# Attention of a decoder layer: a new order of tasks on four engines, the normalised output in two places, a weight conversion in thirds

**Trace summary.** The page is one execution under the profiler, slowest core; times in us unless marked ns, Lnnn a source line. Parts: engine busy times, 40 slices in busy tenths (PEclk is TensorE's granted clock), DMA queues, the critical chain, the costliest instruction groups (busy, mean ns, idle before and its releaser), DMA issues. The chain is left out here.

```text
span 1497.7 us, 47409 instructions
## 1 busy us (share of the span) xinstructions
PE 1299.9 (87%) x16821; PEld 1078.5 (72%) x16821; DVE 1083.6 (72%) x3112; ACT 923.6 (62%) x2287; POOL 724.8 (48%) x974
## 2 busy tenths in 40 slices
PE   4789999999999999999999998755899999999930
PEld 2577788788778878878887887632688888888820
DVE  4778888888888888888888888658455555555537
ACT  3656787787777777777777766514344444444426
POOL 3245556655664664565566544420244444334326
PEclk9999999999999999999999999985999999999975
DMA  9654757667668667767677665029332354332335
GB/s 239 108 92 99 168 146 165 158 175 155 147 168 175 141 152 191 152 146 200 137 161 163 157 114 106 18 97 419 97 79 73 78 165 92 76 77 71 74 143 204
DMA packets 292448, 208.95 MB, mean 140 GB/s; under 512 B 218782, under 2 KB 249630, under 8 KB 289792
## 3 DMA queue, kind: packets, MB, share of 16 engines
q1 hardware_dynamic: 278784, 180.87, 50.7%
q0 software_dynamic: 7136, 18.76, 4.3%
q10 hardware_dynamic: 6304, 6.29, 1.4%
HBM read 93.79 MB, written 65.93 MB: 107 GB/s over the span
## 5 line engine op out<-in xcount | busy, mean ns | idle before, releaser
L1753 PE MATMUL ps_e<-xt,wres 128*128 128x128 f16 x3408 | 343.2, 220 | 6.1 <-DMA xt<-xg 5.1
L1753 PEld LDWEIGHTS ps_e<-xt,wres 128*128 x3408 | 285.4, 98 | 78.1 <-issue 6.9
L1817 ACT ACTIVATE act_g<-ps_e,b 128x128 f32<-128x128 f32 x568 | 162.2, 368 | 208.3 <-PE ps_e L1753 206.2
L1760 PE MATMUL ps_e<-wres,g_hi 128*128 x568 | 214.5, 379 | 0.8 <-DVE g_lo L1840 0.8
L753 ACT ACTIVATE probs<-st_k,nmax 128x128 f32<-128x128 f32 (+1 forms) x512 | 199.9, 448 | 2.2 <-DVE nmax L983 1.9
L1720 POOL DMA_INDIRECT z_scr<-e_y,dst_i x71 | 85.1, 1198 | 210.2 <-DVE e_y L1831 207.0
L983 DVE CUSTOM_DVE_ANT_0 st_k<-ps,causal 128x128 f32<-128x128 f32 (+1 forms) x512 | 160.6, 351 | 28.6 <-PE ps L452 28.6
L760 ACT ACTIVATE pt_hi<-ps 128x384 f16<-128x384 f32 x256 | 125.0, 488 | 55.4 <-PE ps L460 29.9
L1762 PE MATMUL ps_e<-wres,g_lo 128*128 x568 | 154.8, 273 | 0.0
L460 PE MATMUL ps<-ident,probs 128*128 128x128 f32 x768 | 131.2, 280 | 24.5 <-ACT probs L753 19.5
L988 DVE TENSOR_TENSOR pt_lo<-ps,pt_hi 128x384 f16<-128x384 f32 x256 | 141.3, 552 | 6.1 <-ACT pt_hi L760 2.7
(11 more groups left out here) (285 smaller groups left out, 4042.2 us busy)
## 6 DMA issues: line engine op xcount, KB each, us to landing
k_pair<-k_pair SPq DMA_DIRECT2D x96, 256.0 KB, 6.5
st_p<-in_moe_w SPq DMA_DIRECT2D x24, 768.0 KB, 6.4
w_scr<-st_p SPq DMA_DIRECT2D x24, 768.0 KB, 4.2
wres<-w_scr SPq DMA_DIRECT2D x18, 1024.0 KB, 22.8
v_scr<-v_tok SPq DMA_DIRECT2D x32, 512.0 KB, 5.3
v_pos<-v_scr SPq DMA_DIRECT2D x64, 256.0 KB, 5.8
q_st<-st_q SPq DMA_DIRECT2D x64, 128.0 KB, 2.8
z_scr<-zero SPq DMA_DIRECT2D x32, 256.0 KB, 6.6
```

The lines of the kernel that those rows point to most:

```text
L1753: last = mm(out, w(c * FF + f * P, b, P), xt[:, t % X_BUFS, a, c], start=(m == 0), stop=(m == 5))
L1760: mm(out[:, 0:2 * D], g_hi[:, t % G_BUFS, f], w(KC * FF + f * D, 0, 2 * D), start=(f == 0), stop=False, skip_group_check=True)
L1817: nc.scalar.activation(act_g[:, k % 2, f], ps[:, 3 + 2 * (k % 2) + f // 4, (f % 4) * P:(f % 4 + 1) * P], ACT.Gelu, bias=bias[:, f:f + 1], ...
```

**Old kernel.**

- median of 3 executions: 1499.05 us (1498.46 to 1501.37)
- profiled execution: own time, and span of its trace: 1499.4 us, 1497.7 us
- PE, DVE, ACT, POOL busy over the span: 87%, 72%, 62%, 48%
- attention, 300 to 400 us: PE, DVE, ACT, POOL busy: 93.84, 83.85, 78.21, 56.29 us
- start, 0 to 75 us and 75 to 150 us: PE busy: 42.40 us, 68.36 us
- granted TensorE clock, 300 to 400 us: 1.00
- projection weights (`st_p`), from issue to landing: 14.9 us

**Computes.**

```python
x = layernorm(x + attn(x, Wq, Wk, Wv, proj_w, proj_b))          # q, k, v reshaped to (16, 16, 256, 64), causal softmax
x = layernorm(x + xattn(x, ctx_1024, ctx_1024, mask, w_q, w_k, w_v, w_o))
x = layernorm(x + ffn(x, Wr, W1, b1, W2, b2, fw1, fb1, fw2, fb2))  # top 2 of 8 experts, capacity 1280, fallback
```

**Change tried.** The first attention's normalised output `o_norm` is held in two places, used in turn, and the wait for POOL looks one pair further back. ACT's conversion of a piece of expert weights is cut into thirds that stand apart in its list, and POOL waits for each third alone. The lists of tasks of PE, ACT, DVE and POOL are put in another order; part of the difference is only that a step begins elsewhere in the same cycle (POOL's by two steps). The work done is the same.

```diff
-    o_norm = sb("o_norm", [P, 4, HS], F32)
+    o_norm = sb("o_norm", [P, 2, 4, HS], F32)
...
         def normalise(t, g):
...
-            if since(t, 1) or g > 1:
-                dve.wait_ge(s_o_lo, pair)
-            nc.vector.tensor_tensor(o_norm[:], o[:, :, 1:1 + HS],
+            if since(t, 1) or g > 3:
+                dve.wait_ge(s_o_lo, pair - 1)
+            nc.vector.tensor_tensor(o_norm[:, pair % 2], o[:, :, 1:1 + HS],
...
-        def piece(n):
-            act.wait_ge(s_w_in, 16 * (n + 1))
-            act.wait_ge(s_w_out, 16 * (n + 1))
-            nc.scalar.activation(piece_pair[:, :, 0], piece_[:].rearrange("p (b n) -> p b n", n=WBLOCK), ACT.Copy, scale=WP_UP).then_inc(s_w_hi, 1)
-            act.wait_ge(s_w_hi, 2 * n + 1)
-            nc.scalar.activation(piece_[:], piece_[:], ACT.Copy, scale=WP_UP).then_inc(s_w_hi, 1)
+        def piece_high(n, c):
+            if c == 0:
+                act.wait_ge(s_w_in, 16 * (n + 1))
+                act.wait_ge(s_w_out, 16 * (n + 1))
+            part = PIECE // WBLOCK // 3
+            at = slice(c * part, (c + 1) * part)
+            nc.scalar.activation(piece_pair[:, at, 0], piece_[:].rearrange("p (b n) -> p b n", n=WBLOCK)[:, at], ACT.Copy, scale=WP_UP).then_inc(s_w_hi, 1)
+
+        def piece_up(n, c):
+            at = slice(c * PIECE // 3, (c + 1) * PIECE // 3)
+            act.wait_ge(s_w_hi, 6 * n + 2 * c + 1)
+            nc.scalar.activation(piece_[:, at], piece_[:, at], ACT.Copy, scale=WP_UP).then_inc(s_w_hi, 1)
```

PE's list, in the middle of a step, and the end of the step before and its start:

```diff
             if has(s):
                 scores(s, 5)
                 turn_probs(s, 3)
+                pv(s, 2)
+            if has(s - 2):
+                stage_d(s - 2, 3)
             if has(s - 1):
                 stage_c(s - 1, 4)
...
                 scores(s, 6)
             if has(s - 2):
                 stage_d(s - 2, 4)
-            if has(s):
-                pv(s, 2)
-                pv(s, 3)
             if has(s + 2):
                 fill(s + 2, 0)
             if has(s):
+                pv(s, 3)
                 turn_probs(s, 5)
                 scores(s, 7)
...
         def step(s):
+            if has(s + 1):
+                fill(s + 1, 1)
+            if has(s - 1):
+                turn_probs(s - 1, 7)
+            if has(s + 1):
+                fill(s + 1, 2)
+            if has(s):
+                scores(s, 0)
+            if has(s - 1):
+                pv(s - 1, 6)
+                pv(s - 1, 7)
...
```

ACT's list, in the middle of a step:

```diff
+            if s == -1:
+                late_split(0)
+                late_split(1)
             if has(s + 1):
                 hi(s + 1, 5)
-            if has(s - 1):
-                stage_c(s - 1, 3)
             if has(s - 2):
                 stage_d(s - 2, 3)
             if has(s):
-                pt(s, 3)
-                if s == 0:
-                    late_split(3)
-                exps(s, 4)
                 exps(s, 5)
-                o_high(s, 1)
                 pt(s, 4)
-                if s == 0:
-                    late_split(4)
+            if s == 0:
+                late_split(7)
+            if has(s):
+                exps(s, 6)
             if has(s - 1):
                 exp2(s - 1, 0)
...
```

More of the change, by code:

```diff
@@ L221, in run @@
     def run(step, once={}):
-        for s in range(-4, TILES + 4):
+        for s in range(-6, TILES + 6):
             if s in once:
@@ L620, in step @@
         def step(s):
-            if has(s):
-                turn_probs(s, 0)
+            if has(s + 1):
[4 more added lines that the diff above has]
+                fill(s + 1, 2)
+            if has(s):
+                scores(s, 0)
[3 more added lines that the diff above has]
+            if has(s - 2):
+                if s - 1 != TILES:
+                    pv2(s - 2, 0)
+            if has(s):
+                scores(s, 1)
+            if has(s - 2):
+                stage_c(s - 2, 7)
+                if s - 1 == TILES:
+                    pv2(s - 2, 0)
+            if has(s + 1):
+                fill(s + 1, 3)
+            if has(s):
                 scores(s, 2)
@@ L625, in step @@
                 stage_c(s - 1, 0)
+            if has(s):
+                turn_probs(s, 0)
+                scores(s, 3)
             if has(s - 2):
                 pv2(s - 2, 1)
-            if has(s):
-                scores(s, 3)
             if has(s - 1):
                 stage_c(s - 1, 1)
-            if has(s):
-                pv(s, 0)
+            if has(s - 2):
+                stage_d(s - 2, 1)
             if has(s - 1):
                 value_rows(s - 1, 0)
-            if has(s - 2):
-                stage_d(s - 2, 1)
             if has(s):
+                turn_probs(s, 1)
                 scores(s, 4)
-                turn_probs(s, 1)
+            if has(s + 1):
+                fill(s + 1, 4)
             if has(s - 1):
                 value_rows(s - 1, 1)
-            if has(s + 1):
-                fill(s + 1, 4)
             if has(s - 2):
@@ L647, in step @@
             if has(s):
+                pv(s, 0)
                 turn_probs(s, 2)
+            if s == -1:
+                causal_mask()
+            if has(s):
+                pv(s, 1)
             if has(s - 1):
                 stage_c(s - 1, 2)
-            if has(s):
-                pv(s, 1)
             if has(s + 1):
@@ L656, in step @@
                 stage_c(s - 1, 3)
-            if has(s - 2):
-                stage_d(s - 2, 3)
             if has(s):
@@ L683, in step @@
                 turn_probs(s, 6)
-            if has(s + 2):
-                fill(s + 2, 1)
+                pv(s, 5)
             if has(s - 1):
@@ L713, in causal_mask @@
             mm(c7[:, 0:P], ident_big, causal16, start=True, stop=True).then_inc(s_const, 1)
-        run(step, {-1: causal_mask})
+        run(step)
     @block.scalar
@@ L767, in o_high @@
                 act.wait_ge(s_ot, 2 * (t - 1))
-            nc.scalar.activation(o_st[:, p, 2 * (g - 1):2 * (g + 1), 0], o_norm[:], ACT.Copy).then_inc(s_o_hi, 1)
+            nc.scalar.activation(o_st[:, p, 2 * (g - 1):2 * (g + 1), 0], o_norm[:, pair % 2], ACT.Copy).then_inc(s_o_hi, 1)
         def exp2(t, cc):
@@ L825, in stage_d @@
                 nc.scalar.activation(x2_t.rearrange("p c t -> p (c t)"), c7[:, 0:D], ACT.Copy).then_inc(s_x2tc, 1)
-        def piece(n):
-            act.wait_ge(s_w_in, 16 * (n + 1))
-            act.wait_ge(s_w_out, 16 * (n + 1))
-            nc.scalar.activation(piece_pair[:, :, 0], piece_[:].rearrange("p (b n) -> p b n", n=WBLOCK), ACT.Copy, scale=WP_UP).then_inc(s_w_hi, 1)
-            act.wait_ge(s_w_hi, 2 * n + 1)
-            nc.scalar.activation(piece_[:], piece_[:], ACT.Copy, scale=WP_UP).then_inc(s_w_hi, 1)
-        def step(s):
+        def piece_high(n, c):
[9 more added lines that the diff above has]
+            nc.scalar.activation(piece_[:, at], piece_[:, at], ACT.Copy, scale=WP_UP).then_inc(s_w_hi, 1)
+        def step(s):
+            if has(s - 1):
+                exps(s - 1, 7)
+                o_high(s - 1, 3)
+            if s == 0:
+                late_split(2)
+            if has(s - 1):
+                pt(s - 1, 7)
+            if has(s + 1):
+                hi(s + 1, 1)
+            if s == 0:
+                late_split(3)
+            if has(s - 1):
+                o_high(s - 1, 5)
+            if has(s + 1):
+                hi(s + 1, 2)
+            if has(s - 2):
+                if s - 1 != TILES:
+                    exp2(s - 2, 1)
+            if has(s - 1):
+                o_high(s - 1, 7)
+            if has(s - 2):
+                stage_c(s - 2, 7)
             if has(s):
-                pt(s, 0)
-                if s == 0:
-                    late_split(0)
+                exps(s, 0)
+            if 0 <= s - 4 < PIECES:
+                piece_high(s - 4, 0)
             if has(s + 1):
@@ L842, in step @@
                 stage_c(s - 1, 0)
+            if 0 <= s - 4 < PIECES:
+                piece_up(s - 4, 0)
+                piece_high(s - 4, 1)
+            if has(s):
+                pt(s, 0)
+            if 0 <= s - 4 < PIECES:
+                piece_up(s - 4, 1)
+            if has(s):
+                exps(s, 1)
+            if has(s - 1):
+                stage_c(s - 1, 1)
             if has(s):
                 exps(s, 2)
[L845 to L850, removed]
             if has(s - 2):
@@ L854, in step @@
                 pt(s, 1)
-                if s == 0:
-                    late_split(1)
+            if has(s - 1):
+                value_rows(s - 1, 0)
+            if s == 0:
+                late_split(4)
+            if s == -1:
+                causal_mask()
+            if has(s):
+                exps(s, 3)
+            if 0 <= s - 4 < PIECES:
+                piece_high(s - 4, 2)
             if has(s - 1):
                 value_rows(s - 1, 1)
+            if 0 <= s - 4 < PIECES:
+                piece_up(s - 4, 2)
+            if has(s):
+                pt(s, 2)
+            if has(s - 1):
```

(189 more changed lines are left out.)

**Outcome.** The kernel now needs 2.6% less time.

The changed kernel takes 1461.22 us (median of 4 executions, 1455.44 to 1462.25) against 1498.76 us for the kernel before: a ratio of 0.9738, 95% interval 0.971 to 0.9766, about 37.5 us less by the medians. The execution that was profiled took 1455.44 us, 44.0 us less than the profiled one before (1499.4 us), so the traces have to account for 44 us. It is the fastest of the four; the others took 1461.0 to 1462.3 us, and where they lose the 6 us no trace shows.

The account below looks back on a forecast made before the run. PE, busy 93.84 of 100 us in steady attention, was taken to set the pace. 1499 - 20 (waits) + 1 (start) = 1480 us, or 1479 with some drained pipeline back; range 1460 to 1499 us.

Parts of the forecast that it names:

- That PE sets the pace: Attention part: PE is busy 93.84 of 100 us, no other engine above 84; only PE's waits and pipeline draining can be won.
- The steady term: Attention steps: three repeated PE waits, 29.8 us; two thirds won, 20 us, and perhaps a few microseconds of drained pipeline.
- The wait for the exponential of group 4: PE's transpose of the probabilities waits 0.5 us nearly every step for ACT, 15.8 us; `pv(s, 2)` now fills the hole.
- The wait for the low half of the second attention's query: PE's `stage_c` 4 waits for `q_lo`, 5.5 us; the products `pv(s, 2)` now stand ahead of it, so it should shrink.
- The second place takes away the wait for the normalised output: PE's 8.5 us wait for `o_norm` goes back to DVE waiting for POOL to read the single buffer; a second removes that.
- Nothing counted for the second attention's exponential: PE's 7.7 us wait hangs on POOL's `shift` and now stands behind `exps(s, 6)` on ACT; no gain counted.
- New short waits on the thirds and on the maxima: The new order opens short waits on ACT's conversion thirds and groups 2 and 3's maxima, so only two thirds are taken.
- One microsecond lost at the start: At the start `late_split(0)` delays the last query copy some 3 us; less work in step 0 returns two; 1 us charged.
- The way to the other side: PE waits once more in each of 32 steps, 0.9 us each, 29 us against 20 won: about 1508 us; slower 0.15.

**Why the prediction had the direction right and the size wrong.**

The prediction: 1479 us, 20 us less, from two thirds of 29.8 us of three repeated PE waits, with 1 us back from a drained pipeline and 1 us charged at the start. Measured: 1461.22 us, 37.5 us less, and 44.0 us between the two profiled executions.

The main cause is that PE's new list and the new lists of ACT, DVE and POOL fit one another, with two data changes that remove the waits they would run into. Over 25 steady steps of equal work this took 26.2 us out of 724.6. Neither part does it alone: with the data changes alone the kernel took 1496.34 us, with PE's list put back 1535.56 us, with PE's list alone new 1566.49 us, and with the new lists without the data changes 1606.23 us. Which of the lists of ACT, DVE and POOL are needed stays open.

The step that failed is the size of two terms. Of the 24 us that the profiled gain has over the forecast, 13.4 us lie at the start, forecast as 1 us lost and measured as 12.4 us won, and 10.8 us in the 30 steady steps, forecast as 21 us and measured as 31.8 us. (The profiled execution is 5.8 us below the median; by the medians the forecast misses 17.5 us, and no trace splits those.)

- **That PE sets the pace, and that only what it waits can be won, with the draining around it.** Right. Over the 25 steps PE's idle time falls by 19.3 us and its busy time by 6.9 us, which together are the 26.2 us.
- **The steady term: two thirds of three waits, and 1 us of drained pipeline.** Mis-sized in the second part. For 25 steps two thirds of the three waits (13.6, 6.8 and 4.5 us) would be 16.6 us; the listed waits fell by 13.1 us (36.7 to 23.6). Another 13.1 us came from what the wait view does not list: 6.9 us of busy time for the same matmuls and 6.2 us of unlisted idle time. What lies around the waits was worth as much as the waits, not 1 us. That it is drained pipeline is how we read the rows; no run tests it alone.
- **The wait for the exponential of group 4, filled by the products of group 2 (15.8 us).** The wait is gone, for the most part not through this task. Put back alone it cost 4.5 us, and the hole was again 0.54 us wide, but ended by DVE's low half. With PE's list alone new, where the products already stand in the hole, PE still waited 25.1 us in 24 steps for ACT's exponentials: that wait went only when the other lists moved as well.
- **The wait for the low half of the second attention's query (5.5 us), filled by the same products.** Gone from the steady steps, and not through them: with the products put back it is 0.3 us in all.
- **The second place takes away the wait for the normalised output (8.5 us), so that time is won.** The wait went, the time did not: with both data changes and the old lists the kernel took 1496.34 us (ratio 0.9985) and 25 steady steps took 724.6 us, as before. The next wait, for the second attention's exponential, grew from 7.0 to 15.3 us. Waits were added up that lie one behind the other in a step.
- **Nothing counted for the second attention's exponential (7.7 us).** Wrong: it is gone from PE's waits in the trace after. The lists of the other engines took it away: with PE's list put back to the old order it is absent too, and with PE's list alone new it is 12.5 us in 24 steps.
- **New short waits on the thirds and on the maxima.** Half right: each step has two new ones, but for DVE's low half (15.9 us in 25 steps) and none for the maxima, and in 12 steps ACT waits for a piece that hasn't landed. The 25 steps are together some 10 us longer than their usual lengths (26.8 and 28.3 us) add up to.
- **One microsecond lost at the start.** Wrong: 12.4 us won. The last query copy slipped by 2.8 us as forecast, but the first scores start only 0.3 us later (34.95 us before, 35.22 us after), since the transfer ahead of them waits its turn behind the doubling of the keys (30.93 us before, 31.15 us after). And PE's third projection and ACT's splits now run in the hold before the first scores, where PE waits 2.7 us and not 8.1: put back, these two gave up 5.7 us by the trace (the times, 1462.61 us against 1461.22, are too close to show it). Of the remaining 6.7 us, 4.8 lie between the first and the second tile's turn, where PE waits less and runs at a higher mean clock (0.95 before); their cause stays open.
- **The way to the other side, 1508 us by one more wait in each step.** Two new waits stand in each step, of 0.4 us at most, and the sum of all is smaller. But runs with one partner missing show how near the other side is: the last three runs named above, and the six conversions in one place, ahead of the copy that PE waits for, which took 1567.47 us. All are slower than the 1498.76 us of the kernel before.

What each part is worth can't be given as a sum. The data changes alone win 2.6 us, the lists alone lose 107 us, with the whole conversion where that run had it, and together they win 37.5 us.

**What to carry to other kernels.**

Where engines run fixed lists against one another, do not add up the waits of the pacing engine: ask which wait comes next when one goes, and measure on a stretch of equal work whether the step got shorter. Around a wait there can be as much again that no view lists as a wait, here 13.1 us beside 13.1 us. Move lists together, and cut a long job of a helper engine into parts before its place in the list is moved: a part that comes late holds up everything behind it, on each engine that waits for it.

**What the runs showed of the hardware.**

POOL held to its list even where a later task was ready and urgent. With the conversion whole it sat 6.72 us ahead of a low third, and then worked off what stood next. The statistics for the small deviation (0.57 us), which PE needed in the end, were there at 458.3 us, and POOL came to it at 463.7 us, 5.4 us later. The Trainium skill, "PSUM — Partial Sum Buffer", section Engine vs sequencer instructions, states that the queues of ScalarE, VectorE and GpSimd are strictly first in, first out; the trace agrees.

A long hole can cost more than itself. With the six conversions in one place PE waited 2.7 to 4.2 us ahead of one task in each of 24 steps, and behind 20 of these holes it ran at a lower granted clock for some microseconds. PE's first matmul behind the longest hole is at 378.73 us in this timeline of that kernel:

```profile
378.73 0.25 PE L507 MATMUL ps<-c_hi,xw_k 128*128 128x77 f16 x1 [4.22 <-ACT o_t L792]
```

and these are stretches around it, the clock third from the end:

```profile
377.00:380.00 3.00, 1.27 (x15) 1.23 (x16) 1.38 (x3) 2.73 (x6) 2.24 (x4) 0.50 1.16 129
380.00:382.00 2.00, 2.00 (x11) 1.65 (x10) 0.89 (x6) 0.99 (x4) 0.00 (x0) 0.50 1.38 124
382.00:384.00 2.00, 2.00 (x15) 1.68 (x13) 0.28 (x1) 0.26 (x1) 1.41 (x2) 0.67 0.94 205
384.00:386.00 2.00, 2.00 (x24) 1.99 (x23) 0.28 (x1) 0.07 (x1) 0.00 (x0) 1.00 0.01 2
```

While the clock came back from 0.50, the 1.2 GHz level, to 1.00 (2.4 GHz), PE took 4.92 us for the 32 matmuls of the projection. In the next step, behind a hole of 2.7 us, the clock stayed at 1.00 and the same 32 took 3.72 us:

```profile
380.76 4.92 PE L514 MATMUL ps<-proj_pair,o_t 128*128 128x256 f16 x32
...
412.09 3.72 PE L514 MATMUL ps<-proj_pair,o_t 128*128 128x256 f16 x32 [2.69 <-ACT o_t L792]
```

```profile
412.50:437.00 24.50, 23.81 (x325) 20.62 (x323) 21.87 (x71) 16.71 (x42) 11.38 (x18) 1.00 0.71 163
```

The length of the hole alone doesn't tell which way it goes. The four that kept 1.00 were 2.7, 3.0, 3.5 and 3.2 us long (at 412.1, 477.0, 671.9 and 736.3 us), and three others of 2.7 us (at 150.3, 571.6 and 833.6 us) were followed by 0.50. Over 24 steps the lower clock comes with 39.9 us more busy time for the same 9075 matmuls, beside 71.9 us more of waiting. The changed kernel keeps 1.00 over the same steps; its longest listed wait there is 1.6 us.
